# A hybrid of convolution, attention and linear attention on one core: filler matmuls in PE's early waits, folded norms, a new DVE order

## The chip, the cores and the metric

The kernel runs on one core of a Trainium2 chip, as one launch. The metric is the device time in microseconds (us) of that core; lower is better. Engines are called as in the profile: PE (matmuls; PEld its weight loads), DVE (vector), ACT (scalar), POOL (GpSimd) and SP (the queue that issues DMAs).

## The reference

All is fp32. x is 8 x 16 x 16 x 32 (65,536 numbers). Six sublayers, each with a residual:

```python
x = x + conv_attention(group_norm(x))        # L0: attention over 256 positions, per image
x = x + codano(group_norm(x))                # L1: see below
t = tokens(x)                                # 8 x 256 tokens of 32 channels
t = t + linear_attention(layer_norm(t))      # L2: 8 heads, Q (K^T V), no softmax
t = t + stu(layer_norm(t))                   # L2: causal convolution with 16 filters, 4 sets, one picked
t = t + attention16(layer_norm(t))           # L3: 16 heads, softmax
t = t + mixture(layer_norm(t))               # L3: 8 experts, best 2
```

What the change touches is codano's end and the two parts of L2:

```python
attn = instance_norm(fno(attn, proj) + tokens, attn_norm)
m = instance_norm(attn, norm2)
m = gelu(instance_norm(spectral_conv(m, mixer_w1), mixer_norm_1) + skip_w1 * m + skip_b1)
m = instance_norm(spectral_conv(m, mixer_w2), mixer_norm_2) + skip_w2 * m + skip_b2
out = instance_norm(m, mixer_out) + attn
# stu: a set of weights is chosen by softmax(log_weights + gumbel), hard one-hot of the largest
weights = y_hard - y_soft + y_soft
```

## The kernel before

All activations lie on chip: 128 partitions, each with 512 numbers (16 tokens of 32 channels, or one 512-number part of an image). Each engine has one instruction stream written out by hand, in order; between engines and between dependent operations stand semaphore waits. So an instruction that waits holds everything behind it on its engine. The stages follow each other in the order of the reference.

- PE's stream begins at L843. `group_norm` (L826 to L830) is two small matmuls that average over the batch, each waiting for a sum that DVE makes; it is used at the start and again for L1. `turn4` (L832 to L835) turns a tile with four transposes. `keep_clock` (L838 to L841) issues matmuls of `inv` against the identity into a PSUM bank that nobody reads at that time: fillers. A filler of 512 columns is two records in the trace.
- L0: sixteen transposes (L848), rows (L860), scores (L865), values (L870), out products (L898), out projection (L910).
- L1: transposed weights (L924), `turn4`, the key and query spectrum (L932), the token spectrum (L937), the spectra of all heads (L944), inverse transforms (L963), scores (L975), mixer kernels (L981), choice of the STU weights (L987), transposed softmax (L1001), attention spectrum (L1010), its inverse (L1026), then the two mixer products (L1035).
- The mixer products multiply the turned tile with a 512 x 512 matrix that SP's queue gathers from DRAM (L444 to L455): the first matrix after the attention spectrum is done (`attn_spec_ps`), since it overwrites a buffer that this reads, and the second behind it in the same queue.
- Between these, PE makes the convolution kernels of the STU part in sixteen steps of two heads' worth (L996), which ACT copies out of four PSUM banks (L718). `STU_STEPS` says how many steps come in which of five places: ahead of the turned spectrum, ahead of its inverse, behind the inverse, behind the first mixer product, behind the second. ACT's GELU of the first mixer (L727) stands behind ACT's copies of the fourth group.
- On DVE, `image_norm` (L1326 to L1332) is statistics, an inverse root that POOL makes (L481), a scale, a shift and one pass over the tile. `token_norm` (L1334 to L1343) is the layer norm over 32 channels, with a square root on ACT. DVE chooses the set of weights (L1423 to L1440) while PE makes L932. After the second mixer it makes the mixer sum, the last norm, the sums with `an` and `x1` (L1545, L1546), the layer norm, the split into even and odd (L1554), the selections `arsel` and `span` (L1563 to L1565), adds `arsel` to the kernels `hker` (L1570), and then the copies of linear attention: `g3` (L1575), `gram` (L1578), `gv`, `lin_m`, `mbd` (L1587).
- Linear attention on PE: small products of the weights (L1045 to L1058), seven fillers, `turn4` of the norm, L1069 (gram), L1076, L1085, L1093, fillers, L1100, fillers, `turn4`, fourteen fillers of 128 columns, `turn4` of the next norm, and the long convolution L1116 with the kernels `hker`.

Of the kernel before, what the change touches and what calls it, by code (L numbers as in the profile page):

```python
# [6 lines left out]
P = 128  # L7
# [235 lines left out]
STU_STEPS = [range(a, b) for a, b in ((0, 2), (2, 3), (3, 9), (9, 13), (13, 16))]  # L243
# [21 lines left out]
def build(nc, dram, widths, out):  # L265
    ctx = ExitStack()
    with ctx:
        def sb(name, *shape):
            return ctx.enter_context(nc.sbuf_tensor(name, list(shape), F32))
# [120 lines left out]
        powers = sb("powers", P, 2)  # L390
# [72 lines left out]
        def _(pool):  # L463
# [8 lines left out]
            for n, power in enumerate((-0.5, 0.25)):  # L472
                link(nc.gpsimd.memset(powers[:, n:n + 1], power))
# [75 lines left out]

            pool.wait_ge(sem("weighed"), B)  # L550
# [51 lines left out]
        def _(act):  # L602
# [15 lines left out]
            act.wait_ge(sem("pool_chain"), 3)  # L618
# [108 lines left out]
            nc.scalar.activation(m1[:, ::-1], skip[:, :], ACT.Gelu).then_inc(sem("m1_ready"), 1)  # L727
# [95 lines left out]
        def _(pe):  # L823
            mm, tp = nc.tensor.matmul, nc.tensor.transpose

            def group_norm(n):  # L826
                pe.wait_ge(sem("gn_sum"), n + 1)
                mm(ps[:, 7, 0:C], col["batch_mean"], stat[:, 0:C], start=True, stop=True).then_inc(sem("gn_mean"), 1)
                pe.wait_ge(sem("gn_sq"), n + 1)
# [14 lines left out]
            group_norm(0)  # L844
            for g in range(4):
# [7 lines left out]
            pe.wait_ge(sem("pool_chain"), 9)  # L853
# [185 lines left out]

            pe.wait_ge(sem("hker_ready"), C // 2)  # L1040
# [20 lines left out]
            keep_clock(1, 7)  # L1061
# [9 lines left out]
            ins.then_inc(sem("lin_ps"), 1)  # L1071
            pe.wait_ge(sem("lin_dve"), 4)

            for a in range(2):
# [3 lines left out]
                ins.then_inc(sem("lin_ps"), 1)  # L1078
            pe.wait_ge(sem("lin_dve"), 5)
# [16 lines left out]
            keep_clock(3, 3, P)  # L1096
# [669 lines left out]
```

## Time and profile before

| | us |
|---|---|
| median of 3 runs (lowest, highest) | 403.36 (398.07, 403.49) |
| the profiled execution | 403.04 |
| its span, first to last instruction | 401.3 |
| busy: PE / DVE / ACT / POOL | 343.7 / 261.7 / 177.0 / 70.0 |
| mean granted TensorE clock | 0.907 of full |

The granted clock (PEclk) is the share of 2.4 GHz at which PE is let run; it has two levels, 0.50 and 1.00, and a mean between these in a stretch means a change within it. Busy PE is not PE at its peak: a matmul at 0.50 is busy for twice as long. In the timeline a row merges instructions of one line that follow each other; the bracket at its end gives the idle time before it and what ended that.

### The profile page before, as it was taken

How to read it: one execution, taken by the hardware profiler on the slowest of the kernel's cores; microseconds unless marked ns; L12 is line 12 of the kernel's file. 1: busy time of each engine (PE TensorE's matmuls, PEld its weight loads, DVE VectorE, ACT ScalarE, POOL GpSimd, SP SyncE). 2: the span in 40 equal slices, each digit the busy share in tenths (PEclk: the TensorE clock that was granted, in tenths of full speed). 3: DMA queues.
4: the chain of work that ended last, by engine and by line, in shares of the span. 5: the costliest groups of instructions: out<-in, count | busy, mean ns of one | idle time of the engine just before them, and what ended most of it. 6: DMA issues, size and time to landing. Idle time of an engine off the chain costs nothing.

```text
span 401.3 us, 7363 instructions
## 1 busy us (share of the span) xinstructions
PE 343.7 (86%) x2977; PEld 207.5 (52%) x2977; DVE 261.7 (65%) x526; ACT 177.0 (44%) x368; POOL 70.0 (17%) x144
## 2 busy tenths in 40 slices
PE   1486288997997886969999999999999999998991
PEld 0373264463364454934695555555555555553470
DVE  4685769997044287250006368899898998984767
ACT  2575319514276041100002327676767677665231
POOL 4873000007020010000000000212121111223405
PEclk9956669999899689578998999999999999999986
DMA  7800000000122000000000000000000000000000
GB/s 241 372 1 2 0 1 0 0 2 2 32 92 100 12 2 2 3 0 0 0 2 0 2 2 2 2 2 2 2 2 2 2 2 2 2 2 2 0 2 27
DMA packets 5046, 9.27 MB, mean 23 GB/s; under 512 B 2322, under 2 KB 2962, under 8 KB 4626
## 3 DMA queue, kind: packets, MB, share of 16 engines
q1 hardware_dynamic: 5012, 8.79, 6.2%
q8 instruction: 24, 0.39, 0.4%
q14 instruction: 10, 0.08, 0.1%
HBM read 8.51 MB, written 0.54 MB: 23 GB/s over the span
## 4 chain that ended last, share of the span: by engine, by line
PE 65%; DVE 17%; POOL 5%; DMA 4%; ACT 3%; SPq 3%; issue 3%; POOLq 0%; DVEq 0%; ACTq 0%
PE ps L1143 17%; PE ps L1164 9%; PE ps L1116 8%; PE ps L963 5%; DMA x<-mix_shifted 3%; PE ps L841 3%; PE ps L1155 3%; SPq L455 2%; PE ps L1149 2%; PE ps L1137 2%; PE ps L1010 2%; PE ps L1035 2%; POOL arena L597 1%; DVE wT L1372 1%; PE ps L932 1%
## 5 line engine op out<-in xcount | busy, mean ns | idle before, releaser
L1617 DVE TENSOR_REDUCE negm<-ps 128x2 f32<-128x512 f32 x128 | 85.6, 676 | 18.5 <-PE ps L1143 17.4
L774 ACT ACTIVATE probT<-ps 128x512 f32<-128x512 f32 x128 | 69.5, 595 | 39.9 <-PE ps L1149 39.9
L1149 PE MATMUL ps<-zmax,wq 32*128 32x256 f32 x512 | 75.7, 400 | 0.0
L1143 PE MATMUL ps<-wq,zr 32*128 32x256 f32 x512 | 75.4, 400 | 0.0
L1143 PEld LDWEIGHTS ps<-wq,zr 32*128 32x128 f32 x512 | 47.4, 184 | 27.6 <-DVE negm L1617 14.9
L1149 PEld LDWEIGHTS ps<-zmax,wq 32*128 32x128 f32 x512 | 47.9, 184 | 2.2 <-issue 1.2
L581 POOL TENSOR_TENSOR o<-raw,recipT 128x256 f32<-128x256 f32 x32 | 23.5, 734 | 122.3 <-DVE recipT L1639 102.1
L841 PE MATMUL ps<-inv,pack_c 128*128 128x512 f32 (+2 forms) x108 | 40.8, 517 | 0.9 <-DVE stat L1341 0.9
L1164 PE MATMUL ps<-probT,zp 128*32 128x256 f32 x512 | 40.5, 389 | 0.8 <-ACT raw L780 0.8
L1116 PE MATMUL ps<-u,arena 128*128 128x512 f32 (+42 forms) x128 | 32.9, 420 | 1.1 <-DVE u L1595 1.1
L1116 PEld LDWEIGHTS ps<-u,arena 128*128 128x128 f32 x128 | 22.0, 199 | 12.2 <-issue 7.4
L841 PEld LDWEIGHTS ps<-inv,pack_c 128*128 128x128 f32 x108 | 18.8, 216 | 15.7 <-issue 13.9
L1598 DVE TENSOR_TENSOR sq<-ps,span 128x512 f32<-128x512 f32 x1 | 0.7, 691 | 34.8 <-PE ps L834 34.8
L718 ACT COPY arena<-ps 128x512 f32<-128x512 f32 x16 | 14.8, 1075 | 15.2 <-PE ps L996 15.2
L963 PE MATMUL ps<-arena,kq_inv 128*128 128x512 f32 x48 | 20.8, 594 | 0.4 <-issue 0.4
L1164 PEld LDWEIGHTS ps<-probT,zp 128*32 128x32 f32 x512 | 11.0, 108 | 13.5 <-issue 9.4
L613 ACT ACTIVATE root<-stat 128x16 f32<-128x16 f32 (+1 forms) x6 | 1.3, 220 | 35.7 <-DVE stat L1341 22.6
L1627 DVE STREAM_TRANSPOSE sumsT<-raw 128x256 f32<-128x256 f32 x32 | 13.9, 435 | 4.5 <-ACT raw L780 4.5
L751 ACT COPY c<-ps 128x512 f32<-128x512 f32 x1 | 0.6, 585 | 36.4 <-PE ps L1116 36.4
L767 ACT ACTIVATE wq<-ps,pack_c 128x512 f32<-128x512 f32 x16 | 11.1, 691 | 10.8 <-PE ps L1137 10.8
L963 PEld LDWEIGHTS ps<-arena,kq_inv 128*128 128x128 f32 x48 | 9.0, 190 | 11.8 <-issue 11.3
L996 PE MATMUL ps<-phis,arena 128*128 128x256 f32 x64 | 14.7, 381 | 0.0
(333 smaller groups left out, 561.5 us busy)
## 6 DMA issues: line engine op xcount, KB each, us to landing
pack_p<-in_p SPq DMA_DIRECT2D x1, 1372.5 KB, 11.6
fwd<-in_fwd SPq DMA_DIRECT2D x1, 1024.0 KB, 8.9
inv<-in_inv SPq DMA_DIRECT2D x1, 1024.0 KB, 13.6
fwd<-mix_shifted SPq DMA_DIRECT2D x4, 256.0 KB
x<-mix_shifted SPq DMA_DIRECT2D x4, 256.0 KB
kq_fwd<-in_kq_fwd SPq DMA_DIRECT2D x1, 768.0 KB, 6.8
mphi<-in_mphi SPq DMA_DIRECT2D x1, 512.0 KB, 12.0
pack_c<-in_c SPq DMA_DIRECT2D x1, 351.5 KB, 5.2
```

Of the source, the lines that this page charges most:

```text
L581: tt(o3[:, q % 8, :], raw3[:, q % 4, :], recipT[:, q % 2, :], ALU.mult).then_inc(sem("o3"), 1)
L718: nc.scalar.copy(hker[:, :, :].rearrange("p l e -> p e l")[:, 2 * i:2 * i + 2, :], ps[:, 4 + i % 4, :].rearrange("p (e l) -> p e l", e=2)) ...
L774: nc.scalar.activation(probT3[:, h % 8, :], ps[:, 3 + h % 3, :], ACT.Exp, scale=float(C) ** -0.5).then_inc(sem("exp3"), 1)
L841: mm(ps[:, bank, 0:wide], ident, inv[:, 0, 0:wide], start=True, stop=True)
L963: ins = mm(ps[:, bank + g, :], kq_inv[:, m, :], product[:, 4 * g:4 * g + 4, :].rearrange("p h n -> p (h n)"), start=(product is first), st ...
L996: ins = mm(ps[:, 4 + i % 4, (e % 2) * N:(e % 2 + 1) * N], mdiag[:, e, :], phis[:, :], start=True, stop=True)
L1116: ins = mm(ps[:, 2, :].rearrange("p (b n) -> p b n", b=B)[:, :, m:nb], hker[:, 4 * m:4 * m + 4, :].rearrange("p l e -> p (l e)"), u4[:, :, ...
L1143: return mm(ps[:, h % 3, t * N:(t + 1) * N], zr[r, q // 4 * N + t * P:q // 4 * N + (t + 1) * P], wq[r, q % 8, :], start=True, stop=True, t ...
L1149: return mm(ps[:, 3 + h % 3, c * N:(c + 1) * N], wq[r, q % 8, c * P:(c + 1) * P], zmax3[r, q % 2, :], start=True, stop=True, tile_position ...
L1164: ins = mm(ps[32 * j:32 * j + 32, 7, 0:N], zp[:, q // 4 * 2 + c, :], probT3[:, (4 * q + j) % 8, c * N:(c + 1) * N], start=(c == 0), stop=( ...
L1617: V.tensor_reduce(negm[:, h // 4 % 2, :, 32 * (h % 4)], ps[:, h % 3, :].rearrange("p (t n) -> p t n", t=2), AX_X, ALU.max, negate=True).th ...
L1627: V.transpose(sumsT[:, :], raw3[:, q % 4, :]).then_inc(sem("sumsT"), 1)
```

## The change

- PE gets a filler helper, `idle_early`, which multiplies `x0` instead of `inv` (loaded first), and calls of it in L0 and L1; `keep_clock` is called at more places from the attention spectrum to the long convolution, and where it was called before, mostly with other sizes.
- The choice of the set of weights goes from DVE to POOL, with POOL's operations of one number in place of reductions.
- `image_norm` is split: `image_scale` makes only the scale. In the mixers the scale is applied and the skip added in one operation out of PSUM; the shift of the first mixer's norm is given to GELU as its bias, that of the second falls away (a last norm over the same numbers follows), and that of the last norm is subtracted from `x2` later. `an` and `x1` are added to each other ahead of time.
- DVE's selections and kernel sums move behind the copies of linear attention, `span` behind `g3`.
- `STU_STEPS` becomes 1, 1, 6, 3, 5 steps in place of 2, 1, 6, 4, 3.

```diff
-STU_STEPS = [range(a, b) for a, b in ((0, 2), (2, 3), (3, 9), (9, 13), (13, 16))]
+STU_STEPS = [range(a, b) for a, b in ((0, 1), (1, 2), (2, 8), (8, 11), (11, 16))]
...
+            def of_four(dst, four, op):
+                link(ts(pick[:, 48:49], four[:, 0:1], four[:, 1:2], four[:, 2:3], op, op))
+                link(ts(dst, pick[:, 48:49], four[:, 3:4], None, op))
+            pool.wait_ge(sem("p2_in"), 16)
+            link(tt(pick[:, 0:4], col["log_w"], col["gumbel"], ALU.add))
+            of_four(pick[:, 41:42], pick[:, 0:4], ALU.max)
...
+            of_four(pick[:, 46:47], pick[:, 36:40], ALU.add)
+            ts(choose[:, :], col["same_row"], pick[:, 46:47], None, ALU.mult).then_inc(sem("choose_ready"), 1)
+            pool.wait_ge(sem("choose_ready"), 1)
...
-            nc.scalar.activation(m1[:, ::-1], skip[:, :], ACT.Gelu).then_inc(sem("m1_ready"), 1)
+            nc.scalar.activation(m1[:, ::-1], skip[:, :], ACT.Gelu, bias=aff[:, 5:6]).then_inc(sem("m1_ready"), 1)
...
+            def idle_early(bank, times, wide=4 * P):
+                for _ in range(times):
+                    mm(ps[:, bank, 0:wide], ident, x0[:, 0:wide], start=True, stop=True)
             def group_norm(n):
                 pe.wait_ge(sem("gn_sum"), n + 1)
                 mm(ps[:, 7, 0:C], col["batch_mean"], stat[:, 0:C], start=True, stop=True).then_inc(sem("gn_mean"), 1)
+                idle_early(1, 1)
+                if n:
+                    idle_early(1, 1, N)
...
             group_norm(0)
+            idle_early(0, 2)
...
                 pe.wait_ge(sem("alpha_ready"), 8 * a + 8)
+                if a == 0:
+                    idle_early(2, 1)
                 pe.wait_ge(sem("hxs_ready"), a + 1)
...
             ins.then_inc(sem("uT_ps"), 1)
+            idle_early(1, 1)
+            idle_early(1, 1, N)
             group_norm(1)
...
+            idle_early(1, 3)
             pe.wait_ge(sem("tn_ready"), 1)
             turn4(0, lambda c: norm[:, c * P:(c + 1) * P])
+            idle_early(1, 1)
...
+            keep_clock(3, 2)
+            keep_clock(3, 1, N)
             pe.wait_ge(sem("prob_ready"), 1)
...
             ins.then_inc(sem("probT_ps"), 1)
+            keep_clock(3, 1, N)
...
             for n, src in enumerate((m0, m1)):
+                if n:
+                    keep_clock(0, 1)
+                    keep_clock(0, 1, N)
                 pe.wait_ge(sem(f"m{n}_ready"), 1)
                 turn4(1, lambda c: src[:, c * P:(c + 1) * P])
+                keep_clock(0, 1)
                 pe.wait_ge(sem("mixT_ready"), n + 1)
...
+            keep_clock(0, 1)
             pe.wait_ge(sem("hker_ready"), C // 2)
...
-            keep_clock(1, 7)
+            keep_clock(1, 8)
             pe.wait_ge(sem("lin_dve"), 1)
...
+            keep_clock(3, 1, N)
             pe.wait_ge(sem("lin_dve"), 4)
...
+            keep_clock(1, 1, N)
             pe.wait_ge(sem("lin_dve"), 5)
...
-            keep_clock(3, 3, P)
+            keep_clock(3, 1)
+            keep_clock(3, 1, N)
             pe.wait_ge(sem("lin_zT_ready"), 1)
...
-            keep_clock(3, 2, P)
+            keep_clock(3, 1, N)
             pe.wait_ge(sem("lin_out_ready"), 1)
             turn4(0, lambda c: lT4[:, c, :])
-            keep_clock(3, 14, P)
+            keep_clock(3, 5)
             pe.wait_ge(sem("stu_z"), 1)
             turn4(1, lambda c: norm[:, c * P:(c + 1) * P])
+            keep_clock(3, 1)
             pe.wait_ge(sem("stu_zT_ready"), 1)
...
-                link(V.tensor_scalar(skip[:, ::-1], src[:, :], col["mixer_skip_w" + k], col["mixer_skip_b" + k], ALU.mult, ALU.add))
+                link(V.tensor_tensor(aff[:, 4:5], col["mixer_skip_b" + k], col["mixer_norm_b" + k], ALU.add))
+                link(V.tensor_scalar(skip[:, ::-1], src[:, :], col["mixer_skip_w" + k], aff[:, 4:5], ALU.mult, ALU.add))
+                if n == 0:
+                    link(V.tensor_tensor(an[:, :], an[:, :], x1[:, :], ALU.add))
                 dve.wait_ge(sem("mix_ps"), n + 1)
-                link(image_norm(ps[:, 3, :], "mixer_norm_g" + k, "mixer_norm_b" + k, sq[:, :]))
+                image_scale(ps[:, 3, :], "mixer_norm_g" + k)
+                link(V.scalar_tensor_tensor(skip[:, :], ps[:, 3, :], aff[:, 1:2], skip[:, :], ALU.mult, ALU.add))
                 if n == 0:
-                    V.tensor_tensor(skip[:, :], skip[:, :], sq[:, :], ALU.add).then_inc(sem("m1_sum"), 1)
+                    V.tensor_scalar(aff[:, 5:6], mv[:, 0:1], aff[:, 1:2], -1.0, ALU.mult, ALU.mult).then_inc(sem("m1_sum"), 1)
...
-            link(image_norm(skip[:, :], "mixer_out_g", "mixer_out_b", sq[:, :]))
-            link(V.tensor_tensor(sq[:, :], sq[:, :], an[:, :], ALU.add))
-            link(V.tensor_tensor(x2[:, :], x1[:, :], sq[:, :], ALU.add))
+            image_scale(skip[:, :], "mixer_out_g")
+            link(V.scalar_tensor_tensor(x2[:, :], skip[:, :], aff[:, 1:2], an[:, :], ALU.mult, ALU.add))
...
             V.scalar_tensor_tensor(parts, ps[:, 4:8, 0:P], col["key_low"], parts,
                                    ALU.mult, ALU.add).then_inc(sem("g3"), 1)
+            chosen(span[:, :], col["spans"], pick[:, 24:28])
             dve.wait_ge(sem("lin_ps"), 2)
...
+            link(V.tensor_scalar(aff[:, 2:3], mv[:, 0:1], aff[:, 1:2], col["mixer_out_b"], ALU.mult, ALU.subtract))
+            link(V.tensor_scalar(x2[:, :], x2[:, :], aff[:, 2:3], None, ALU.subtract))
+            chosen(arsel[:, :], col["ar"], pick[:, 32:36])
+            dve.wait_ge(sem("hker_ready"), C // 2)
+            for j in range(4):
+                r = slice(32 * j, 32 * j + 32)
+                k = hker[r, j:j + AR, :].rearrange("p l e -> p (l e)")
+                V.tensor_tensor(k, k, arsel[r, :], ALU.add).then_inc(sem("hker_ar"), 1)
             dve.wait_ge(sem("turned"), 5)
```

## Rows read from the trace of the kernel before

**Rows 1.** windows by stage: length, busy us (instructions) of PE, PEld, DVE, ACT, POOL; PEclk, DMA

```profile
19.20:36.20 17.00, 13.02 (x68) 9.52 (x68) 13.18 (x18) 11.44 (x40) 11.64 (x44) 0.50 0.01 2
...
43.00:56.70 13.70, 7.33 (x31) 6.67 (x32) 9.34 (x32) 4.03 (x11) 0.57 (x1) 0.50 0.00 1
...
128.40:131.80 3.40, 1.50 (x8) 0.81 (x7) 1.52 (x3) 2.40 (x4) 0.00 (x0) 1.00 0.25 96
131.80:138.60 6.80, 6.05 (x7) 2.52 (x8) 0.96 (x2) 0.00 (x0) 0.00 (x0) 0.50 0.00 0
...
145.40:148.90 3.50, 3.50 (x5) 1.35 (x4) 3.33 (x6) 0.68 (x2) 0.23 (x1) 0.51 0.01 2
...
159.10:169.30 10.20, 9.34 (x131) 8.68 (x128) 1.33 (x4) 1.68 (x4) 0.00 (x0) 0.50 0.01 3
...
172.70:176.20 3.50, 0.66 (x4) 0.42 (x4) 2.29 (x8) 0.21 (x1) 0.00 (x0) 1.00 0.00 0
176.20:183.00 6.80, 6.02 (x8) 2.53 (x9) 0.72 (x1) 0.00 (x0) 0.00 (x0) 0.50 0.00 0
```

**Rows 2.** timeline of PE, lead-in: start us, us, engine, line, output<-inputs, shape, count

```profile
12.73 3.43 PE L848 MATMUL ps<-pack_c,arena 128*128 128x128 f32 x16 [3.52 <-DVE arena L1352]
```

**Rows 3.** timeline of PE: the norms ahead of the second layer; fillers of 128 columns

```profile
51.00 1.11 PE L834 MATMUL ps<-pack_c,norm 128*128 128x128 f32 x4 [3.41 <-DVE norm L1332]
...
52.98 4.70 PE L932 MATMUL ps<-tnT,kq_fwd 128*128 128x128 f32 x24 [0.87 <-DVE tnT L1419]
...
169.19 3.37 PE L841 MATMUL ps<-inv,pack_c 128*128 128x128 f32 x28
```

**Rows 4.** timeline: last operation of the choice on DVE; POOL's next work

```profile
56.18 0.29 DVE L1440 TENSOR_SCALAR choose<-pack_c,pick 128x128 f32<-128x128 f32 x1
...
92.62 3.51 POOL L552 MEMSET arena<- 128x4096 f32 x1 [42.76 <-PE ps L975]
```

**Rows 5.** timeline of PE: the attention spectrum

```profile
101.51 3.38 PE L1010 MATMUL ps<-arena,pT 128*32 128x512 f32 x16 [0.65 <-DVE pT L1510]
...
104.72 1.89 PE L1010 MATMUL ps<-mdiag,pT 128*32 128x512 f32 x16
```

**Rows 6.** chain that ended last, around the second mixer: start us, us, what

```profile
118.78 13.64 DMA x<-mix_shifted
```

**Rows 7.** timeline of PE and DVE: the two mixer products

```profile
122.12 3.67 PE L1035 MATMUL ps<-fwd,mT 128*128 128x512 f32 x8 [1.21 <-DMA fwd<-mix_shifted]
...
131.62 0.69 DVE L1535 COPY mT<-ps 128x512 f32<-128x512 f32 x1 [1.84 <-PE ps L834]
...
132.55 6.70 PE L1035 MATMUL ps<-x,mT 128*128 128x512 f32 x8 [1.04 <-DMA x<-mix_shifted]
```

**Rows 8.** timeline of DVE: behind the second mixer product

```profile
141.69 0.81 DVE L1332 TENSOR_SCALAR sq<-ps,aff 128x512 f32<-128x512 f32 x1
...
142.53 0.69 DVE L1543 TENSOR_TENSOR mixers<-mixers,sq 128x512 f32<-128x512 f32 x1
...
145.59 0.55 DVE L1332 TENSOR_SCALAR sq<-mixers,aff 128x512 f32<-128x512 f32 x1
...
151.88 0.69 DVE L1343 SCALAR_TENSOR_TENSOR norm<-ctr,stat 128x512 f32<-128x512 f32 x1
...
157.98 0.21 DVE L1578 COPY gram<-ps 128x64 f32<-128x64 f32 x1
```

**Rows 9.** timeline of PE: kernel steps and fillers behind the second mixer product

```profile
139.09 2.75 PE L996 MATMUL ps<-phis,arena 128*128 128x256 f32 x12
...
144.99 7.97 PE L841 MATMUL ps<-inv,pack_c 128*128 128x512 f32 x14
```

**Rows 10.** window of the selections and kernel sums that DVE does ahead of gram

```profile
153.70:157.30 3.60, 1.84 (x128) 1.68 (x121) 3.20 (x13) 0.32 (x1) 0.00 (x0) 1.00 0.02 5
```

**Rows 11.** timeline of PE: linear attention at half pace

```profile
159.90 1.93 PE L1085 MATMUL ps<-arena,nT 32*32 32x64 f32 x64 [0.52 <-DVE arena L1580]
...
164.06 3.53 PE L1100 MATMUL ps<-arena 128*128 128x64 f32 x16
```

More of the change, by code:

```diff
@@ L471, in _ @@
             tt, ts = nc.gpsimd.tensor_tensor, nc.gpsimd.tensor_scalar
-            for n, power in enumerate((-0.5, 0.25)):
+            for n, power in enumerate((-0.5, 0.25, -1.0)):
                 link(nc.gpsimd.memset(powers[:, n:n + 1], power))
@@ L548, in _ @@
             inverse_root(aff[:, 3:4], aff[:, 0:1])
+            def of_four(dst, four, op):
[4 more added lines that the diff above has]
+            of_four(pick[:, 41:42], pick[:, 0:4], ALU.max)
+            ts(pick[:, 4:8], pick[:, 0:4], pick[:, 41:42], None, ALU.subtract).then_inc(sem("pick_max"), 1)
+            pool.wait_ge(sem("pick_exp"), 1)
+            of_four(pick[:, 42:43], pick[:, 8:12], ALU.add)
+            link(tt(pick[:, 43:44], pick[:, 42:43], powers[:, 2:3], ALU.pow))
+            link(ts(pick[:, 12:16], pick[:, 8:12], pick[:, 43:44], None, ALU.mult))
+            of_four(pick[:, 44:45], pick[:, 12:16], ALU.max)
+            link(ts(pick[:, 16:20], pick[:, 12:16], pick[:, 44:45], -float(SETS), ALU.is_equal, ALU.mult))
+            link(tt(pick[:, 20:24], pick[:, 16:20], col["rank4"], ALU.add))
+            of_four(pick[:, 45:46], pick[:, 20:24], ALU.min)
+            link(ts(pick[:, 24:28], pick[:, 20:24], pick[:, 45:46], None, ALU.is_equal))
+            link(tt(pick[:, 28:32], pick[:, 24:28], pick[:, 12:16], ALU.subtract))
+            link(tt(pick[:, 32:36], pick[:, 28:32], pick[:, 12:16], ALU.add))
+            link(tt(pick[:, 36:40], pick[:, 32:36], col["own_set"], ALU.mult))
+            of_four(pick[:, 46:47], pick[:, 36:40], ALU.add)
+            ts(choose[:, :], col["same_row"], pick[:, 46:47], None, ALU.mult).then_inc(sem("choose_ready"), 1)
+            pool.wait_ge(sem("choose_ready"), 1)
             pool.wait_ge(sem("weighed"), B)
@@ L1517, in _ @@
             link(V.tensor_tensor(norm[:, :], ps[:, 0, :], y1[:, :], ALU.add))
-            link(V.bn_stats(bn6[:, :], norm[:, :]))
-            link(V.bn_aggr(mv[:, :], bn6[:, :]))
-            inverse_root(V.tensor_scalar(aff[:, 3:4], mv[:, 1:2], EPS, None, ALU.add))
-            link(V.tensor_tensor(aff[:, 1:2], aff[:, 0:1], col["attn_norm_g"], ALU.mult))
+            image_scale(norm[:, :], "attn_norm_g")
             link(V.tensor_scalar(aff[:, 4:5], mv[:, 1:2], aff[:, 1:2], aff[:, 1:2], ALU.mult, ALU.mult))
@@ L1551, in _ @@
             dve.wait_ge(sem("lin_dve"), 1)
+            dve.wait_ge(sem("choose_ready"), 1)
             dve.wait_ge(sem("hker_ps"), C // 2)
@@ L1557, in _, with chosen @@
             V.tensor_copy(nT[:, :, :].rearrange("p h d -> p (h d)"), ps[:, 2, 0:HEADS2 * C]).then_inc(sem("lin_dve"), 1)
-            for out_, src in ((arsel[:, :], col["ar"]), (span[:, :], col["spans"])):
-                w = pick[:, 32:36] if src is col["ar"] else pick[:, 24:28]
+            def chosen(out_, src, w):
                 n = src.shape[1] // SETS
@@ L1565, in _ @@
                     link(V.scalar_tensor_tensor(out_, src[:, i * n:(i + 1) * n], w[:, i:i + 1], out_, ALU.mult, ALU.add))
-            dve.wait_ge(sem("hker_ready"), C // 2)
-            for j in range(4):
-                r = slice(32 * j, 32 * j + 32)
-                k = hker[r, j:j + AR, :].rearrange("p l e -> p (l e)")
-                V.tensor_tensor(k, k, arsel[r, :], ALU.add).then_inc(sem("hker_ar"), 1)
             dve.wait_ge(sem("g3_high"), 1)
```

29 lines of the change are left out of this document (6 added, 23 removed).

## The prediction, made before the change ran

> **What bounds the kernel now.** I read four views in this order: the windows by stage with the granted clock, the chain of waits, the timeline around each place that the diff touches, and the same work at both clock levels. The windows come first because most of the added lines are filler matmuls on PE, and fillers can only pay where PE runs slowly on the path. The granted clock has two levels, 1.2 and 2.4 GHz, printed as 0.50 and 1.00. It stands at 0.50 in six stretches that the edits reach: the L0 attention (17 us), the norms ahead of the second layer (13.7 us), the attention spectrum (its first 3 us, seen in the pace of its matmuls [rows 5]), the second mixer product (6.8 us), the linear attention (3.5 and 10.2 us) and the start of the long convolution (6.8 us) [rows 1]. A fall follows a stretch in which PE did little: 1.50 us of 3.40 before 131.8, 0.66 us of 3.50 before 176.2 [rows 1]. It rose again after steady work: the fillers of L841 ran without a gap from 145.0, at 0.50 until 148.9, and faster after that [rows 1, 9].
>
> Outside those stretches the chain goes through DVE (norms), one DMA (the second mixer's matrix) and PE. From 210 us on nothing is edited.
>
> The profiled execution took 403.04 us: a span of 401.3 us and 1.74 us around it. The median of the three runs is 403.36 us, so the sum made against 403.04 stands for it; one run took 398.07 us, so 5 us move from execution to execution without any edit.
>
> **The change, part by part.**
>
> *Lead-in.* The windows record no fall ahead of 19 us, but the sixteen transposes of L848 took 3.43 us, 0.21 us each [rows 2], while matmul records of the same 128 columns take 0.12 us at 1.00 [rows 3]: PE starts slow. One filler during the first statistics and two after them give it work ahead of these transposes. Full pace would save 16 x 0.09 = 1.5 us, less about 0.3 us because the second eight wait for DVE's second half: 1.2 us at most. The fillers end about when the transposes may start, so the clock may rise too late: 0 to 1.2, I take 0.6.
>
> *L0 attention.* PE is busy 13.02 of 17.00 us at half pace, but most of that lies beside ACT and DVE, busy 11.44 and 13.18 us [rows 1]. The one filler ahead of the out products can raise the clock for the last of them only. I take 0.4 us, bounds -0.2 (the filler itself in the way) and 0.9.
>
> *Second layer's norms.* L932, 24 records in 4.70 us at half pace, would take 24 x 0.12 = 2.9 us; the turn ahead of it, 1.11 us, about half [rows 3]. At most 1.8 + 0.5 = 2.3 us, both on the chain. Between the bursts there are now fillers of 1.3, 1.3, 2.6 and 0.9 us. If the clock falls all the same, the three after the weights take 5.1 us in place of 2.6 and hold back the turn by up to 1.7 us; PE is then at work for so long that it rises before L932. Bounds -0.7 to 2.3, I take 2.0.
>
> *Set choice to POOL.* DVE ended the choice at 56.47 us, 1.2 us before L932 ended [rows 3, 4]; without the move it would have stood in the way of the earlier L932. POOL stands idle for 42.76 us ahead of its memset at 92.62 [rows 4], so some 21 small operations cost nothing there. Without that cover they would add several us. ACT's exponential of it waits a little behind POOL, with nothing due behind it until L932 ends.
>
> *Attention spectrum.* The first sixteen matmuls of L1010 took 3.38 us, the next sixteen of the same shape 1.89 us [rows 5]. The fillers ahead of it (2.1 and 0.4 us) fit into PE's waits for the softmax. Saving 1.5 us, bounds 0 and 1.5. The mixers' DMAs wait for L1010's end on SP's queue, so they start earlier by the same amount.
>
> *First mixer.* Four DVE passes become fewer here, and the steps of the convolution kernels (16 in all, 2, 1, 6, 4, 3) become 1, 1, 6, 3, 5. None of it shortens this part: the second mixer's matrix landed at 132.42 us [rows 6], the turned tile was copied at 132.31 us, and L1035 began at 132.55 [rows 7]. DMA and compute ended together, and only compute gets faster. I take 0; if the transfer has slack that the semaphore hides, up to 0.8.
>
> *Second mixer product.* It took 6.70 us at 0.50, the first one 3.67 us at 1.00 [rows 7]. PE now gets 1.3 us of filler ahead of the GELU's output and 0.9 us ahead of the matrix, in the stretch whose 1.50 us of work preceded the fall [rows 1]. I take 3.0, bounds 0 and 3.0.
>
> *Folded norms.* After the second mixer DVE loses its 0.3 us shift and a sum of 0.69 us (the 0.81 us pass stays, with the sum in it), then a shift, a pass of 0.55 and two sums of 0.69 us for one operation of 0.69 us [rows 8]: 1.0 + 1.6 = 2.6 us, so the norm that ended at 152.57 would end at 149.97. But PE isn't there. Two more kernel steps now stand between the mixer product and the small products: three took 2.75 us, so the fillers that began at 144.99 [rows 9] begin 1.85 us later, at 146.85. Eight of them are 16 records of 0.43 us (L1035's eight of the same shape: 3.67 us [rows 7]) = 6.9 us, so the turn of the norm starts at 153.75, where the seven ended at 152.96 [rows 9]. DVE's gain becomes a wait for PE. What is left comes from DVE's order: the 3.20 us of selections and kernel sums that stood ahead of gram [rows 10] are mostly moved behind it, so gram follows its product at once: turn at 153.75, plus 0.7 us for it and 2.0 us for the 128 products of L1069 (PE busy 1.84 us with them [rows 10]), plus 0.35 with the copy = 156.8 against 158.19 [rows 8]. That saves 1.4 us. If a half-clock stretch of 3.4 us falls into the fillers as it did before, it costs 1.7 us of that: -0.3. I take 0.5.
>
> *Linear attention from gram on.* All at 0.50 for 10.2 us [rows 1]. On the path lie L1085 (1.93 us) and L1100 (3.53 us) [rows 11]; half of each is 2.7 us. Fillers of 0.4, 0.4, 1.3 and 0.4 us fill waits of about their own length at full pace; at half pace the third overruns by 1.2 us. Bounds -0.8 and 2.7, I take 1.6. The moved selections, kernel sums and the shift of x2 (0.3 + 0.55 us) come to about 3.4 us on DVE behind its last copy, beside L1100, a copy and a turn of about the same length at full pace, so they cost 0 to 0.4; I count 0.
>
> *Long convolution.* L1116 ran its first 6 us at 0.50 [rows 1], 3.0 us too long. Five wide fillers (4.3 us) now end near 173.3 in place of 172.6, and one of 0.9 us follows the turn. Between them PE still waits some 1.8 us for the norm, so the work just ahead of L1116 is about that which preceded the fall at 131.8. An even bet between all of the 3.0 us and a short fall that leaves 1.0 of it: I take 2.0, bounds 0 and 3.0.
>
> Sum: 0.6 + 0.4 + 2.0 + 1.5 + 0 + 3.0 + 0.5 + 1.6 + 2.0 = 11.6 us, so 403.04 - 11.6 = 391.4 us.
>
> The clock rows bear on one more rule. Ahead of the fall at 131.8 PE had been idle for 1.9 us in all [rows 1], in two pieces. The Trainium skill (TensorE: Matmul & The Clock Gate, "Why this matters for your kernels") asks for no long idle gaps between bursts of matmuls; by that rule the shorter waits that the fillers leave would keep every stretch at 1.00, and the time would be that of the first rival below, 387.0 us, in place of 391.4. The trace shows a fall behind short gaps too, so I don't take it as enough.
>
> **The rivals.**
>
> *Every stretch holds.* All upper ends: 1.2 + 0.9 + 2.3 + 1.5 + 3.0 + 1.4 + 2.7 + 3.0 = 16.0, so 387.0 us. For it: hardly any wait over 1.8 us is left. Against it: the fall at 131.8 [rows 1].
>
> *The clock falls all the same.* The fillers only move the falls. Left are L1010 (1.5), half of the mixer product (1.5) and 0.5 each in the norms and the convolution, against 0.3 and 0.8 lost to late fillers: 2.9 us, 400.1 us. For it: L1085 and L1069 are 32x32 pieces, and PE was busy 9.34 of 10.20 us without the clock rising before 169.3 [rows 1].
>
> *Slower: the eight fillers run at half pace throughout.* Then 16 x 0.85 = 13.6 us from 146.85 put the turn at 160.4 and gram at 163.5, 5.3 us late. This decides once the other parts together give less than 5.3 us; with L1010 and 0.8 us of the norms left it is 403.04 + 5.3 - 2.3 = 406 us. Against it: the seven fillers before ended their half-paced stretch after 3.5 us [rows 1, 9].
>
> *The folding does nothing.* In the first mixer I expect just that (the DMA); after the second the 2.6 us are hidden behind PE. This is in the forecast already.
>
> **How the numbers follow.** Chances: forecast 0.50, every stretch holds 0.18, falls all the same 0.26, slower rival 0.06. About 2% is what a measurement of this kernel can tell from no change; 2% under the median is 395.3 us. Faster takes in all of "holds", 0.46 of the forecast and 0.09 of the third case: 0.73. Same: 0.23. Slower by over 2% needs more than the one mechanism above, 411 us: 0.04. The range goes from just below "holds", 386.0 (the matrix' slack of 0.8 included), up into the third case, to 397.5.
>
> **What would show it.** Right: a granted clock of 1.00 in L932, in all of L1010 and in the second L1035 (near 3.7 us, where it was 6.70); L1035 still released by the DMA; PE's fillers, not DVE's norm, ahead of the turn after L1058; gram right behind L1069; the choice on POOL over by some 57 us, with nobody waiting. Wrong: half-paced L1035 or L1116 (the third case), the second mixer starting early against L1010 (the DMA had slack), DVE late for x3 (the moved sums not covered), or fillers lasting past 156 us.

## The result and the profile after

The changed kernel took 387.86 us in the median (386.63 to 388.10), the kernel before 402.40 us beside it: 0.9652 of the time, 95% interval 0.9575 to 0.9729. The profiled execution took 387.65 us, a span of 385.9 us. The sum of the prediction was made against 403.04 us, so 15.4 us went where 11.6 were forecast. The executions of the kernel before differ by more than those of the changed one: all 31 on record took 395.42 to 405.55 us, 401.09 in the median, so against that median the changed kernel gains 13.2 us.

The page of the changed kernel, PE's busy share and the granted clock in 40 slices of 9.6 us:

```profile
PE 350.5 (91%) x3005; PEld 203.4 (53%) x3005; DVE 257.4 (67%) x509; ACT 177.1 (46%) x368; POOL 85.8 (22%) x166
...
PEclk9957999999999999999989999999999999999986
```

The mean clock rose from 0.907 to 0.965. Up to 190 us only the L0 attention (slices 3 and 4) still stands at half pace. The windows by stage answer to [rows 1] (start and end; sum; busy time and count on PE, PEld, DVE, ACT and POOL; granted clock; DMA share; GB/s):

```profile
19.20:36.20 17.00, 15.08 (x74) 9.43 (x74) 12.61 (x18) 11.40 (x39) 11.48 (x43) 0.60 0.01 2
43.00:56.70 13.70, 11.41 (x54) 7.03 (x54) 7.44 (x17) 5.60 (x17) 7.29 (x18) 1.00 0.00 1
...
113.00:132.00 19.00, 16.37 (x55) 9.15 (x55) 7.81 (x19) 7.52 (x10) 0.82 (x2) 1.00 0.19 74
132.00:148.00 16.00, 15.62 (x280) 10.19 (x282) 10.48 (x28) 7.73 (x11) 1.63 (x3) 1.00 0.00 1
146.00:157.00 11.00, 10.46 (x276) 7.68 (x275) 4.70 (x15) 2.27 (x5) 0.00 (x0) 1.00 0.02 4
161.00:171.00 10.00, 8.23 (x23) 3.82 (x23) 2.53 (x6) 0.07 (x1) 0.00 (x0) 1.00 0.00 0
```

The timeline of PE, changed kernel: the lines that answer to [rows 2, 3, 5, 7, 9, 11].

```profile
11.88 3.00 PE L883 MATMUL ps<-pack_c,arena 128*128 128x128 f32 x16
...
49.29 0.66 PE L868 MATMUL ps<-pack_c,norm 128*128 128x128 f32 x4 [1.67 <-DVE norm L1388]
...
50.82 2.92 PE L973 MATMUL ps<-tnT,kq_fwd 128*128 128x128 f32 x24
...
98.11 1.92 PE L1054 MATMUL ps<-arena,pT 128*32 128x512 f32 x16 [0.22 <-DVE pT L1548]
...
127.69 3.67 PE L1083 MATMUL ps<-x,mT 128*128 128x512 f32 x8 [0.95 <-DMA x<-mix_shifted]
131.20 4.48 PE L1037 MATMUL ps<-phis,arena 128*128 128x256 f32 x20
...
138.91 7.13 PE L875 MATMUL ps<-inv,pack_c 128*128 128x512 f32 x16
145.88 0.60 PE L868 MATMUL ps<-pack_c,norm 128*128 128x128 f32 x4
...
150.59 1.09 PE L1136 MATMUL ps<-arena,nT 32*32 32x64 f32 x64
...
153.76 1.90 PE L1152 MATMUL ps<-arena 128*128 128x64 f32 x16
...
162.76 0.66 PE L868 MATMUL ps<-pack_c,norm 128*128 128x128 f32 x4 [1.48 <-DVE norm L1399]
```

L973 is L932 of before (4.70 us there), L1054 is L1010, L1083 is L1035 (6.70 us), L875 is the filler line. The timeline of DVE, changed kernel, which answers to [rows 8]:

```profile
141.36 0.69 DVE L1399 SCALAR_TENSOR_TENSOR norm<-ctr,stat 128x512 f32<-128x512 f32 x1
...
148.54 0.23 DVE L1611 COPY gram<-ps 128x64 f32<-128x64 f32 x1 [3.63 <-PE ps L1118]
...
157.03 0.69 DVE L1631 TENSOR_TENSOR x<-x,ps 128x512 f32<-128x512 f32 x1 [0.16 <-PE ps L868]
```

DVE has its norm at 142.05 us, and PE turns it at 145.88: the eight fillers stand in between.

Where the 15.4 us came from, by the starts and ends of the same work in both profiles (each gain is the growth of the lead from one mark to the next):

| stretch | forecast | gained |
|---|---|---|
| lead-in, to L860 / L895 | 0.6 | 1.27 |
| L0 attention, to the turn of the norm | 0.4 | 0.44 |
| norms of the second layer, to the attention spectrum | 2.0 | 1.69 |
| attention spectrum | 1.5 | 1.47 |
| first mixer, to the second product's start | 0 | 0.0 |
| second mixer product | 3.0 | 3.03 |
| folded norms, to the product with gram | 0.5 | 1.40 |
| linear attention, to the sum x3 | 1.6 | 3.12 |
| long convolution | 2.0 | 2.99 |
| sum | 11.6 | 15.4 |

### The profile page after: what moved, and what is told of

The parts are those of the page before. It is cut to its first block, busy times and chain, and to the rows that moved or that the text cites. A ratio compares the mean times of both kernels' runs of the same rounds, so it can differ in the third digit from the quotient of the medians.

```text
span 385.9 us, 7425 instructions
## 1 busy us (share of the span) xinstructions
PE 350.5 (91%) x3005; PEld 203.4 (53%) x3005; DVE 257.4 (67%) x509; ACT 177.1 (46%) x368; POOL 85.8 (22%) x166
## 4 chain that ended last, share of the span: by engine, by line
PE 68%; DVE 14%; DMA 4%; POOL 4%; ACT 3%; SPq 3%; issue 2%; POOLq 0%; DVEq 0%; ACTq 0%
PE ps L1196 18%; PE ps L1217 9%; PE ps L1169 8%; PE ps L1004 5%; PE ps L875 5%; DMA x<-mix_shifted 4%; PE ps L1208 3%; SPq L455 3%; PE ps L1202 2%; PE ps L1190 2%; POOL arena L623 2%; PE ps L1054 1%; DVE wT L1428 1%; PE ps L1228 1%; ACT arena L744 1%
## 5 line engine op out<-in xcount | busy, mean ns | idle before, releaser
L875 PE MATMUL ps<-inv,pack_c 128*128 128x512 f32 (+2 forms) x112 | 50.3, 571 | 0.9 <-DVE stat L1397 0.9
L875 PEld LDWEIGHTS ps<-inv,pack_c 128*128 128x128 f32 x112 | 19.7, 195 | 19.9 <-issue 17.8
L1169 PE MATMUL ps<-u,arena 128*128 128x512 f32 (+42 forms) x128 | 29.9, 395 | 0.3 <-DVE u L1636 0.3
L1169 PEld LDWEIGHTS ps<-u,arena 128*128 128x128 f32 x128 | 20.9, 190 | 10.0 <-issue 5.5
L793 ACT ACTIVATE wq<-ps,pack_c 128x512 f32<-128x512 f32 x16 | 11.1, 691 | 10.8 <-PE ps L1190 10.8
## 6 DMA issues: line engine op xcount, KB each, us to landing
pack_p<-in_p SPq DMA_DIRECT2D x1, 1372.5 KB, 10.8
inv<-in_inv SPq DMA_DIRECT2D x1, 1024.0 KB, 13.2
```

Source lines behind the costliest of these rows:

```text
L875: mm(ps[:, bank, 0:wide], ident, inv[:, 0, 0:wide], start=True, stop=True)
L1169: ins = mm(ps[:, 2, :].rearrange("p (b n) -> p b n", b=B)[:, :, m:nb], hker[:, 4 * m:4 * m + 4, :].rearrange("p l e -> p (l e)"), u4[:, :, ...
```

## The experiments

The theory: nearly all of the gain is the clock, held by the fillers, and each group of fillers pays for its own stretch. The rivals: the folding and DVE's order carry it, or the fillers only move the falls on. A second question was what the 3.8 us are worth by which PE's eight fillers run behind DVE's norm.

The measurements, in us. "Spectrum" is the start of the attention spectrum's first product in the profiled execution, "rest" the span from there to its end; the rest compares the edits behind the lead-in better than the medians, for a reason that the last section shows. The ratio of each kernel is to executions of the kernel before that ran beside it, whose medians were 400.44 to 402.40 us.

| kernel | median (lowest to highest) | ratio to before, interval | spectrum | rest |
|---|---|---|---|---|
| before | 402.40 (398.07 to 403.49) | | 101.51 | 299.8 |
| changed | 387.86 (386.63 to 388.10) | 0.9575 to 0.9729 | 98.11 | 287.8 |
| fillers undone | 398.29 (395.82 to 399.14) | 0.9915 to 0.9993 | 103.22 | 293.3 |
| fillers only | 389.64 (387.14 to 390.48) | 0.968 to 0.984 | 98.00 | 290.7 |
| early fillers undone | 391.70 (390.05 to 393.04) | 0.9663 to 0.9926 | 102.60 | 287.6 |
| mixer fillers undone | 390.05 (389.27 to 390.43) | 0.9663 to 0.9848 | 97.15 | 290.4 |
| convolution fillers undone | 388.44 (387.98 to 389.04) | 0.9627 to 0.981 | 96.27 | 290.7 |
| folding undone | 387.35 (386.88 to 388.14) | 0.9638 to 0.9802 | 97.33 | 287.7 |
| choice on DVE | 386.72 (386.05 to 387.36) | 0.964 to 0.9779 | 97.76 | 287.8 |
| old steps | 384.92 (383.69 to 386.62) | 0.9529 to 0.9736 | 96.26 | 285.6 |
| four fillers | 383.61 (382.92 to 384.21) | 0.9552 to 0.9686 | 98.09 | 284.3 |
| four, folding undone | 385.28 (384.74 to 385.57) | 0.959 to 0.9757 | 96.25 | 286.9 |
| four, old DVE order | 385.10 (384.43 to 387.39) | 0.9603 to 0.9755 | 96.41 | 286.2 |
| six, old steps | 383.58 (383.25 to 384.26) | 0.9565 to 0.9701 | 97.80 | 284.2 |

### All fillers out, and fillers alone

The first takes the new fillers out (`idle_early` and the added `keep_clock` lines) and gives the old ones their sizes back; the second is the kernel before with the new fillers and nothing else.

```diff
-            keep_clock(3, 2)
-            keep_clock(3, 1, N)
             pe.wait_ge(sem("prob_ready"), 1)
...
-            keep_clock(1, 8)
+            keep_clock(1, 7)
...
-            keep_clock(3, 5)
+            keep_clock(3, 14, P)
             pe.wait_ge(sem("stu_z"), 1)
-            keep_clock(3, 1)
```

> All new fillers are taken out and the old ones have their old sizes; the folding, DVE's order, the POOL choice and the kernel steps stay. Clock theory (the gain is the clock that the fillers keep up; the DVE edits give 1.4 us at most): the granted clock falls again at the places of before, the second mixer product takes 6.7 us again, the long convolution starts at half pace: about 401 us, within 2 us of the kernel before. DVE theory (the shorter DVE chain and its new order carry a good part): 396 us or less.

> The kernel before with all fillers of the change and nothing else (choice on DVE, old folding, old order, old kernel steps). Clock theory: 388 to 390 us, that is at most 2 us behind the changed kernel, from gram that waits for DVE's selections (DVE's norm 2.6 us later, PE 1.8 us earlier with the old steps). DVE theory: 393 us or more.

Beside both, the kernel before took 400.47 us in the median. Without the new fillers the time is 398.29 us, with them alone 389.64: 2.2 and 10.8 us less. So the fillers carry most of the gain, but not all of it. The windows of the first, with the granted clock third from the end, show the falls of before again in the norms, the second mixer product and the convolution:

```profile
44.00:58.00 14.00, 7.85 (x34) 7.19 (x35) 6.25 (x16) 4.03 (x11) 6.02 (x19) 0.50 0.00 0
...
133.00:142.00 9.00, 7.74 (x14) 3.83 (x15) 1.77 (x6) 0.22 (x1) 0.00 (x0) 0.62 0.01 4
143.00:155.00 12.00, 10.80 (x157) 6.54 (x155) 9.81 (x24) 5.89 (x9) 1.07 (x2) 1.00 0.01 1
170.00:178.00 8.00, 5.58 (x10) 2.72 (x11) 2.17 (x5) 0.00 (x0) 0.00 (x0) 0.57 0.00 0
```

From 143 to 170 us, though, the clock holds at 1.00 in that execution with the fillers of before, which the profile of before does not show. What differs there are DVE's edits and the kernel steps. PE waits only 0.41 us for gram where it waited 2.71 us (timeline of PE: before, then fillers undone):

```profile
158.25 1.13 PE L1076 MATMUL ps<-pack_p,gram 32*32 32x256 f32 x16 [2.71 <-DVE gram L1578]
...
157.44 1.07 PE L1117 MATMUL ps<-pack_p,gram 32*32 32x256 f32 x16 [0.41 <-DVE gram L1599]
```

From the start of this product to the sum x3 it took 8.10 us, against 11.19 before and 8.07 in the changed kernel. So the 3.1 us of the linear attention, the largest gain of any stretch, also come without the new fillers. With the fillers alone the same stretch took 9.65 us, half of the gain. These are single profiled executions.

The second kernel loses 2.9 us against the changed one in the rest, all of it ahead of the convolution (167.56 against 164.57 us). Its timeline of PE (line numbers are its own: L1100 is L1126 of the changed kernel, L849 the fillers, L1110 is L1136) shows how:

```profile
150.37 1.70 PE L1100 MATMUL ps<-pack_p,gram 32*32 32x256 f32 x16 [2.08 <-DVE gram L1607]
151.99 1.22 PE L849 MATMUL ps<-inv,pack_c 128*128 128x256 f32 x2
153.15 1.52 PE L1110 MATMUL ps<-arena,nT 32*32 32x64 f32 x64
```

With DVE's old tail and order PE waits 2.08 us for gram, and the three pieces of work behind that wait take 1.70 + 1.22 + 1.52 = 4.4 us where they take 1.06 + 0.70 + 1.09 = 2.9 in the changed kernel. With the old order alone, and four fillers, the wait is 0.42 us (below) and no fall follows, so here the late norm and the order act together. DVE's edits are thus worth something for the clock too, which the prediction did not count.

### One group of fillers at a time

Without the fillers of lead-in, L0 attention and norms:

```diff
 def idle_early(bank, times, wide=4 * P):
-    for _ in range(times):
+    for _ in range(0):
         mm(ps[:, bank, 0:wide], ident, x0[:, 0:wide], start=True, stop=True)
```

> The changed kernel without the fillers on x0 in L0 and ahead of L1. Clock theory: L0's transposes and the key and query spectrum at half pace again, 3.5 to 4 us more: 391.5 us. Rival (the POOL choice and DVE carry this part, or the clock's fall moves elsewhere): within 1.5 us of the changed kernel.

391.70 us: 3.8 us more in the median. In the profiled execution all of the loss lies ahead of the spectrum (102.60 against 98.11), and the rest is unchanged (287.6). The spectrum comes 1.1 us later than even in the kernel before, so the 4.5 us lost here are more than the 3.4 us that the change had gained up to that point. From its timeline of PE:

```profile
12.14 3.68 PE L883 MATMUL ps<-pack_c,arena 128*128 128x128 f32 x16 [3.58 <-DVE arena L1408]
...
51.14 1.11 PE L868 MATMUL ps<-pack_c,norm 128*128 128x128 f32 x4 [3.41 <-DVE norm L1388]
...
53.13 5.09 PE L973 MATMUL ps<-tnT,kq_fwd 128*128 128x128 f32 x24 [0.87 <-DVE tnT L1475]
```

Without the fillers around the mixers' turns:

```diff
-                if n:
-                    keep_clock(0, 1)
-                    keep_clock(0, 1, N)
                 pe.wait_ge(sem(f"m{n}_ready"), 1)
                 turn4(1, lambda c: src[:, c * P:(c + 1) * P])
-                keep_clock(0, 1)
```

> The changed kernel without the fillers around the mixers' turns alone. Clock theory: the second mixer product takes 6.7 us in place of 3.67, all of it on the path: 390.9 us. Rival (the clock holds there without them, thanks to the fillers ahead): 387.9 us.

390.05 us, and 2.6 us in the rest. PE waits 1.66 us for the GELU and 1.84 us for the matrix, does a turn of 0.66 us between them, and the second product takes 6.57 us. The window of it, at clock 0.54:

```profile
125.00:132.00 7.00, 5.48 (x7) 2.41 (x8) 1.09 (x3) 0.00 (x0) 0.00 (x0) 0.54 0.03 10
```

With the old fillers of 128 columns ahead of the convolution:

```diff
-            keep_clock(3, 5)
+            keep_clock(3, 14, P)
             pe.wait_ge(sem("stu_z"), 1)
             turn4(1, lambda c: norm[:, c * P:(c + 1) * P])
-            keep_clock(3, 1)
```

> The changed kernel with the old fillers between the two turns ahead of the long convolution (fourteen of 128 columns, none behind the second turn). Clock theory: the convolution starts at half pace, its first 6 us lose 3 us: 390.9 us. Rival (the clock holds from the linear attention on): 388 us or less.

Expected was 390.9 us, measured 388.44. The clock falls again, but for 3.2 us only. The windows at half clock (columns as above):

```profile
137.00:140.50 3.50, 3.50 (x28) 1.61 (x6) 2.98 (x9) 1.06 (x3) 0.00 (x0) 0.59 0.02 5
...
165.00:168.20 3.20, 3.20 (x5) 1.28 (x4) 0.00 (x0) 0.00 (x0) 0.00 (x0) 0.50 0.00 0
```

The convolution takes 31.61 us, against 29.91 with the fillers and 32.90 before: the fillers save 1.7 us of it here, not 3.0. In the same execution the eight fillers at 137 us ran their first 3.5 us at 0.59 and took 8.83 us in place of 7.13, with no edit near them (together 3.4 us; the rest grew by only 2.9, since the next fillers behind the convolution took 5.32 us in place of 6.45):

```profile
137.04 8.83 PE L875 MATMUL ps<-inv,pack_c 128*128 128x512 f32 x16
```

That is the stretch of the slower rival, and it comes and goes with the execution.

### PE's eight fillers against DVE's norm

```diff
-            keep_clock(1, 8)
+            keep_clock(1, 4)
```

> The changed kernel with four fillers in place of eight behind the small products of linear attention. If PE's fillers hold back the norm's turn there (it started 3.8 us behind DVE's norm), the turn comes 3.4 us earlier and the whole is 384.5 us. Rival (the eight are needed for the clock): the clock falls in linear attention and the time is 388 us or more.

383.61 us: faster than the changed kernel, whose fastest run took 386.63. In the rest the gain is 3.5 us. The turn starts at 142.46 in place of 145.88, and the clock stays at 1.00 behind it:

```profile
138.92 3.70 PE L875 MATMUL ps<-inv,pack_c 128*128 128x512 f32 x8
142.46 0.60 PE L868 MATMUL ps<-pack_c,norm 128*128 128x128 f32 x4
```

So the wait for PE is real, and half of the fillers hold the clock as well. What the other edits are worth depends on it. With eight fillers I put the four passes of the tail and the separate shift back (folding undone), or the old steps of the convolution kernels:

```diff
-            image_scale(skip[:, :], "mixer_out_g")
-            link(V.scalar_tensor_tensor(x2[:, :], skip[:, :], aff[:, 1:2], an[:, :], ALU.mult, ALU.add))
+            link(image_norm(skip[:, :], "mixer_out_g", "mixer_out_b", sq[:, :]))
+            link(V.tensor_tensor(sq[:, :], sq[:, :], an[:, :], ALU.add))
+            link(V.tensor_tensor(x2[:, :], x1[:, :], sq[:, :], ALU.add))
```

```diff
-STU_STEPS = [range(a, b) for a, b in ((0, 1), (1, 2), (2, 8), (8, 11), (11, 16))]
+STU_STEPS = [range(a, b) for a, b in ((0, 2), (2, 3), (3, 9), (9, 13), (13, 16))]
```

> The changed kernel with the mixers' and the last norm's operations as they were (no folding, no later shift of x2); all else as changed. If DVE's gain of 2.6 us is only a wait for PE's eight fillers: no change, 387.9 us within 0.5. If the folding shortens the path: 390.5 us.

> The changed kernel with the old kernel steps (2, 1, 6, 4, 3 in place of 1, 1, 6, 3, 5). If PE's stream behind the second mixer product sets the turn of the norm, two steps fewer there bring it 1.8 us earlier, with nothing lost ahead of it since the DMA sets the second product: 386.0 us. Rival (the GELU, one ACT copy later, sets the second mixer product): the product starts up to 0.9 us later and the whole is 387 to 389 us.

The folding is worth nothing behind eight fillers: 387.35 us, the rest 287.7 against 287.8. The old steps are better than the new ones by 2.2 us in the rest: two steps fewer stand between the second product and the fillers (2.75 us of steps in place of 4.48), and ahead of the product they fill a wait for the DMA (0.95 us in the changed kernel, none shown here). With four fillers, the folding undone by the same edit, or the selections and kernel sums back ahead of gram:

```diff
+            chosen(arsel[:, :], col["ar"], pick[:, 32:36])
+            chosen(span[:, :], col["spans"], pick[:, 24:28])
+            dve.wait_ge(sem("hker_ready"), C // 2)
...
             dve.wait_ge(sem("g3_high"), 1)
```

> The changed kernel with four fillers in place of eight ahead of the last turn (as in the run with four fillers, 383.61 us), and with the four passes of the mixer's tail and the separate shift of the last norm put back. With eight fillers the folding was worth nothing (387.35 against 387.86 us), because PE's fillers ended 3.8 us behind DVE's norm. Theory: with four fillers the norm sets the turn, so each of the 2.6 us of DVE work put back now counts: turn some 2.6 us later than 142.46 us, about 386.2 us. Rival: the folding is worth nothing here either: within 0.7 us of 383.6.

> The changed kernel with four fillers in place of eight ahead of the last turn, and with the selections and kernel sums put back ahead of gram in DVE's order. Theory: they take 3.2 us of DVE and stand between the norm's products and the copy of gram, which with four fillers waited only 0.24 us for PE, while the cover they have now (behind DVE's last copy, beside the products of the linear attention) becomes empty waiting: gram 2 to 3 us later, 385.5 to 386.5 us. Rival: the order is free, because what DVE does early it needn't do late: 383.6 us within 0.7.

Both cost something now: 1.7 and 1.5 us in the medians, less than expected, 2.6 and 1.9 us in the rest. The timeline of PE shows who waits, in the first kernel for the norm, in the second for gram:

```profile
143.13 0.66 PE L868 MATMUL ps<-pack_c,norm 128*128 128x128 f32 x4 [0.46 <-DVE norm L1399]
```

```profile
145.84 1.07 PE L1126 MATMUL ps<-pack_p,gram 32*32 32x256 f32 x16 [0.42 <-DVE gram L1617]
```

In both profiles the four fillers took 5.40 us in place of 3.70, the half-paced stretch again. The costs do not come from it: in the first kernel PE waits for the norm behind the fillers all the same, and in the second DVE works without idle time from its norm to gram. Last, the old steps and `keep_clock(1, 6)`, meant to end with DVE's norm:

> The changed kernel with the convolution-kernel steps of before (2, 1, 6, 4, 3) and six fillers in place of eight. With the old steps and eight fillers the time was 384.92 us, and the fillers, from 135.16 to 142.2 us, ended 1.2 us behind DVE's second product with the norm (about 141.0 us). Six end at 140.5 us, so DVE sets the turn: 1.2 to 1.6 us gained, 383.5 us, the time of four fillers with the new steps (383.61). Rival: a fall of the clock behind the shorter run of fillers takes it back: 385 us or more.

383.58 us, as expected and as good as four fillers with the new steps. Of the kernels that ran, these two are the fastest, 1.1% under the changed one, and not to be told apart.

### The choice on POOL

The 21 small operations of POOL become 16 on DVE again, between the copy of the turned tile and the copy of xkq:

```diff
+            link(V.tensor_tensor(pick[:, 0:4], col["log_w"], col["gumbel"], ALU.add))
...
+            V.tensor_scalar(choose[:, :], col["same_row"], pick[:, 46:47], None, ALU.mult).then_inc(sem("choose_ready"), 1)
             dve.wait_ge(sem("xkq_ps"), 1)
```

> The changed kernel with the set choice back on DVE, between the copy of the turned tile and the copy of xkq; all else as changed (387.86 us). The choice took DVE from 52.76 to 56.47 us before, 3.7 us; from 50.6 us on it would now end at 54.3 us, and the copy of xkq that it stands ahead of started at 54.29 us. Theory: worth 0 to 0.5 us, 387.9 to 388.4 us. Rival, from the prediction: the choice stands in the way of the earlier products, 1.2 us or more: 389 us. Third: POOL's small operations, some of them stretched to 2 to 4 us beside DVE's products, cost DVE something that comes back: under 387.4 us.

386.72 us. By the median that is where the third rival was put (under 387.4 us), but the rest is 287.8, as in the changed kernel, so the 1.1 us are not shown to be the edit's. From the turn of the norm to the copy of xkq it is 53.97 - 49.04 = 4.93 us with the choice on DVE, and 54.29 - 49.29 = 5.00 with it on POOL: DVE ends the choice just as the products arrive. No worth of the move shows, in either direction. Its timeline of DVE (L1470 is L1440 of before, L1472 the copy of xkq):

```profile
53.77 0.29 DVE L1470 TENSOR_SCALAR choose<-pack_c,pick 128x128 f32<-128x128 f32 x1
53.97 0.42 DVE L1472 COPY xkq<-ps 128x256 f32<-128x256 f32 x1
```

## Why the prediction came out as it did

The time lies inside the range, but at the first rival (every stretch holds, 387.0 us, chance 0.18) and not at the forecast of 391.4 us. The mechanism named, a clock held by fillers, is what the runs show for the norms, the attention spectrum, the second mixer product and part of the convolution. In the linear attention it was DVE's edits as well, as one execution without the new fillers shows. Three terms (folded norms, linear attention, convolution) came out too small because I took the clock to hold in part where it held throughout; the lead-in came out too small for another reason. That the sum of the first rival fits to 0.6 us is in part luck: it has 3.2 us for the L0 attention and the norms, which gave 2.13, and 2.7 us for the linear attention, which gave 3.12.

- **Lead-in**, 0.6 taken, 1.27 gained. Only 0.43 us of it are the sixteen transposes (3.00 us in place of 3.43); they also began 0.85 us earlier. Of that, 0.64 us were there before any filler: DVE's first operation starts when the input lands, at 4.01 us before and at 3.37 us in the changed kernel (timeline of DVE):

```profile
4.01 1.01 DVE L1296 TENSOR_REDUCE stat<-x 128x32 f32<-128x512 f32 x1 [4.01 <-DMA x<-in_x]
...
3.37 1.01 DVE L1349 TENSOR_REDUCE stat<-x 128x32 f32<-128x512 f32 x1 [3.37 <-DMA x<-in_x]
```

  In the twelve other profiles it starts at 3.39 to 3.60 us, without the early fillers too, so this part of the gain is not theirs. With the same early fillers the transposes took 2.17 to 3.00 us in the other profiles.
- **L0 attention**, 0.4 taken, 0.44 gained, which is luck: the out products (L935) took 3.53 us in this execution and 2.38 to 2.52 us in four others with the same fillers. By that difference of 1.0 us I estimate some 1.4 us for these, over my upper bound of 0.9.
- **Norms**, 2.0 taken, 1.69 gained. Up to the end of L973 the gain was 2.23 us, the bound being 2.3; 0.5 us went again, because the copy of xkq began 0.55 us behind the last record of L973 where it began 0.04 us behind it before. Ends of matmuls are modelled, so whether this is a wait is left open. The two runs without the early fillers show 0.56 us there, so the fillers do not make it.
- **Attention spectrum** (1.47 for 1.5), **first mixer** (0 for 0) and **second product** (3.03 for 3.0) hold. The second product is still released by the DMA; its matrix took 13.58 us, as before [rows 6], and started earlier by what L1054 gained. With the fillers out the product is back at 6.57 us, so its term is shown by an experiment. The first sixteen matmuls of the spectrum took 3.31 us with all new fillers out and 1.92 us with only the early ones out, so that term belongs to the fillers right ahead of it.
- **Folded norms**, 0.5 taken, 1.40 gained, which is the 1.4 us worked out there before 0.9 was taken off for a half-paced stretch in the fillers. That stretch did not come in this execution, though it did in three others. The mechanism came out as put: the turn was forecast 14.5 us behind the end of the second product and came at 145.88 - 131.36 = 14.5 us, and undoing the folding changed nothing. What I had not drawn from it is that fewer fillers are faster by 3.5 us. With the fillers alone nothing is gained here: from the end of the second product to the product with gram it took 19.00 us, as before, against 17.60 in the changed kernel.
- **Linear attention**, 1.6 taken, 3.12 gained, over my upper bound of 2.7. The cause was wrong in part: I put the gain down to the fillers, but with none of the new ones, behind a wait for gram of 0.41 us in place of 2.71, the stretch was as fast (8.10 us against 8.07). The clock held at 1.00 through all of it, so the overrun of the third filler (1.2 us at half pace) never came. The bound was too low as well: it counted L1085 and L1100, which gained 0.84 and 1.63 us, and left out the turn ahead of x3 (1.06 to 0.66 us) and the small product L1093 (0.53 to 0.41 us). The cover for the moved DVE work just holds: it ends at 156.88, and x3 waits 0.16 us for PE.
- **Long convolution**, 2.0 taken as an even bet, 2.99 gained: no fall. The experiment adds that a fall there need not cost the 3.0 us of before; it cost 1.7, so of the 2.99 us that much is shown to be the fillers'.
- **Choice on POOL**: nothing, as taken. Its reason missed: the choice was to be over by 57 us and lasted to 66.1. The cover held all the same, since the first product that needs it starts at 92.49 us. On DVE it would not have stood in the way either.

Against the first rival I had set the fall at 131.8 us behind two short waits [rows 1]. That fall is real, and it comes back when the mixer fillers go. The error was to carry it over to a kernel in which those waits are filled. In the changed kernel waits of 1.67 us (ahead of 49.29) and 1.48 us (ahead of 162.76) stand alone between work, and the clock stays. With edits taken out it fell behind a wait of 2.08 us (fillers only), and behind waits of 2.65 and 1.15 us with a turn between them (convolution fillers undone). The Trainium skill's advice against idle gaps between bursts of matmuls (TensorE: Matmul & The Clock Gate, "Why this matters for your kernels") agrees with the changed trace from the norms to the convolution; in the L0 attention the clock was at 0.60 with PE busy 15.08 of 17.00 us.

## What to carry to other kernels

Price a stretch at half clock by the same work at full clock, and when every wait ahead of it gets a filler, expect most or all of that price back: here all of it in the second mixer product and the convolution of the profiled execution, while three other executions kept a half-paced stretch in the fillers themselves, which made these 1.7 us longer. A wait can also be taken away on the engine that PE waits for, as DVE's order did ahead of gram. Then look at which engine each filler now keeps waiting: fillers that outlast the engine they wait for cost their overhang, and they make the work saved on that engine worthless until they are cut (here eight to four, 3.5 us). Where a product waits for a DMA, independent PE work belongs ahead of it and not behind (the old steps, 2.2 us).

## What the runs showed of the hardware that was not expected

**Small POOL operations stretch beside DVE's products.** The timeline of POOL, changed kernel, the end of the choice, and that of DVE at the same time:

```profile
54.87 0.20 POOL L569 TENSOR_TENSOR pick<-pick 128x4 f32<-128x4 f32 x1
55.15 2.20 POOL L570 TENSOR_TENSOR pick<-pick 128x4 f32<-128x4 f32 x1
57.43 2.13 POOL L571 TENSOR_TENSOR pick<-pick,pack_c 128x4 f32<-128x4 f32 x1
59.67 0.37 POOL L552 TENSOR_SCALAR pick<-pick 128x1 f32<-128x1 f32 x1
60.13 4.44 POOL L553 TENSOR_SCALAR pick<-pick 128x1 f32<-128x1 f32 x1
```

```profile
55.00 2.29 DVE L1485 TENSOR_TENSOR arena<-xkq,wk 128x2048 f32<-128x2048 f32 x1
57.21 2.29 DVE L1485 TENSOR_TENSOR arena<-xkq,pack_p 128x2048 f32<-128x2048 f32 x1
...
60.02 2.28 DVE L1485 TENSOR_TENSOR arena<-xkq,wq 128x2048 f32<-128x2048 f32 x1
62.22 2.28 DVE L1485 TENSOR_TENSOR arena<-xkq,pack_p 128x2048 f32<-128x2048 f32 x1
```

An operation on 4 columns took 0.20 us alone and 2.20 us beside a product of two SBUF tiles, and one on a single column 4.44 us across two such products; each ended within 0.1 us of the product beside it. The Trainium skill (GPSIMD Engine Reference, "1. Specifications") says that POOL shares its SBUF interfaces with VectorE and contends with DVE instructions that have two SBUF inputs; the rows agree, and show that a tiny operation can wait out the whole of a large one. DVE's products kept their 2.29 us.

**The lead-in differs between executions of the same instructions.** With the same early fillers the first sixteen transposes took 2.17 us in four of the profiles and up to 3.00 us in others, with a recorded clock of 1.00, and the attention spectrum began between 96.25 and 98.11 us: 1.86 us that no edit made. Differences of that size between two medians here say little by themselves, which is why the rest behind the spectrum stands beside them. Two places hold the difference: the transposes, 0.83 us, and the out products of L0, 2.38 to 2.52 us in the same four profiles and 3.10 to 3.53 us in the others (timeline of PE, changed kernel, then old steps):

```profile
31.50 3.53 PE L935 MATMUL ps<-arena,hx 128*32 128x256 f32 x32
...
30.68 2.49 PE L935 MATMUL ps<-arena,hx 128*32 128x256 f32 x32
```

The granted clock rises between 34 and 35 us in the first and between 31 and 32 us in the second. Three of these four are also the profiles with the half-paced stretch in the fillers at 137 us; the fourth has the old steps. What makes the clock rise earlier in one execution than in another stays open.
